# A six-stage decoder kernel: order of a weight load, a power operation behind indirect DMAs, smaller pads, and two later weight loads

**Trace summary.** The page is one execution under the profiler, slowest core; times in us unless marked ns, Lnnn a source line. Parts: engine busy times, 40 slices in busy tenths (PEclk is TensorE's granted clock), DMA queues, the critical chain, the costliest instruction groups (busy, mean ns, idle before and its releaser), DMA issues. The chain is left out here.

```text
span 3283.9 us, 58105 instructions
## 1 busy us (share of the span) xinstructions
PE 2982.5 (91%) x24902; PEld 1831.8 (56%) x24902; DVE 1140.1 (35%) x2344; ACT 831.2 (25%) x1640; POOL 472.4 (14%) x719
## 2 busy tenths in 40 slices
PE   8977999999989999999976989999969999998498
PEld 4433455555545476676754666666635555554456
DVE  3450122222222111010104566565531454545542
ACT  2212344444430011111112222222212222221130
POOL 0000000000013211111113233233320000000100
PEclk9998999999989999999996888888879999998799
DMA  2010111110013455565632000000020010100521
GB/s 82 1 39 35 42 62 52 52 36 19 26 42 101 153 187 177 183 194 172 200 101 101 2 2 2 2 2 2 2 84 19 22 36 24 36 27 9 208 108 57
DMA packets 58307, 221.87 MB, mean 68 GB/s; under 512 B 8848, under 2 KB 9969, under 8 KB 45253
## 3 DMA queue, kind: packets, MB, share of 16 engines
q1 hardware_dynamic: 45892, 193.93, 16.6%
q0 software_dynamic: 12160, 24.25, 3.9%
HBM read 170.64 MB, written 47.51 MB: 66 GB/s over the span
## 5 line engine op out<-in xcount | busy, mean ns | idle before, releaser
L880 PE MATMUL PS<-moe_rowsT,moe_wg 128*128 128x256 f32 x800 | 182.6, 381 | 28.1 <-issue 28.1
L1084 DVE TENSOR_TENSOR moe_hid<-PS,moe_sg 128x512 f32<-128x512 f32 x50 | 34.6, 691 | 491.1 <-ACT moe_sg L933 491.1
L567 ACT ACTIVATE ca_E<-PS 128x800 f32<-128x800 f32 (+1 forms) x192 | 159.7, 832 | 132.2 <-PE PS L471 130.2
L458 PE MATMUL PS<-ca_wv,ca_ctx 128*128 128x512 f32 (+1 forms) x384 | 188.6, 615 | 0.1
L880 PEld LDWEIGHTS PS<-moe_rowsT,moe_wg 128*128 128x128 f32 x800 | 150.0, 190 | 62.6 <-issue 44.4
L880 PE MATMUL PS<-moe_rowsT,moe_w 128*128 128x256 f32 x800 | 180.8, 379 | 0.0
L1862 PE MATMUL PS<-ma_wv,ma_ctx 128*128 128x512 f32 (+1 forms) x384 | 176.9, 604 | 0.8 <-DVE ma_V L1972 0.8
L892 PE MATMUL PS<-moe_w,moe_hid 128*128 128x512 f32 x400 | 175.8, 592 | 1.5 <-issue 1.5
L439 PE MATMUL PS<-ca_ctx,ca_wk 128*128 128x361 f32 x512 | 172.0, 479 | 2.4 <-DVE ca_QT L595 2.4
L1942 ACT ACTIVATE ma_E<-PS,ma_shift,ma_scale 128x800 f32<-128x800 f32 (+1 forms) x96 | 97.8, 1019 | 269.9 <-PE PS L1884 267.9
L1852 PE MATMUL PS<-ma_ctx,ma_wk 128*128 128x361 f32 x512 | 164.0, 473 | 0.7 <-ACT ma_QT L1929 0.7
(11 more groups left out here) (422 smaller groups left out, 5038.8 us busy)
## 6 DMA issues: line engine op xcount, KB each, us to landing
moe_w<-in_moe_W SPq DMA_DIRECT2D x52, 1024.0 KB, 7.2
moe_wg<-in_moe_Wg SPq DMA_DIRECT2D x26, 1024.0 KB, 4.9
slots<-ca_zero SPq DMA_DIRECT2D x10, 1320.0 KB
moe_rows<-slots SPq DMA_DIRECT2D x25, 528.0 KB, 8.1
ca_ctx<-in_ctxT SPq DMA_DIRECT2D x16, 722.0 KB
ma_ctx<-in_ctxT SPq DMA_DIRECT2D x16, 722.0 KB
homes<-X SPq DMA_DIRECT2D x32, 200.0 KB
rb_w_a<-in_L_ffn_wq SPq DMA_DIRECT2D x1, 4096.0 KB
```

The lines of the kernel that those rows point to most:

```text
L458: mm = eng.matmul(PS[0:n, proj_bank(b, 8 + m), :], ctx[:, b % 2, c, at:at + n], wv[:, c, :], start=c == 0, stop=c == C - 1)
L567: eng.activation(E[0:n, o % 2, u % 3, :, :], PS[0:n, 4:8, 0:2 * T], ACT.Exp, scale=HEAD_X ** -0.5).then_inc(s_e, 1)
L880: mm = eng.matmul(PS[:, k, o * ROWS:(o + 1) * ROWS], w[:, par, c, h * P:(h + 1) * P], rowsT[:, i % 2, c, :], start=c == 0, stop=c == C - 1)
```

**Starting point.**

| what | value |
|---|---|
| time, median of 3 runs | 3281.77 us (3278.2 to 3284.56) |
| the profiled execution | 3285.71 us, span 3283.9 us |
| PE (TensorE matmul) busy | 2982.5 us (91%) |
| PEld (weight loads) busy | 1831.8 us (56%) |
| DVE busy | 1140.1 us (35%) |
| ACT (ScalarE) busy | 831.2 us (25%) |
| POOL busy | 472.4 us (14%) |
| PE idle ahead of L415, first product of the context attention, for a load | 12.5 us |
| PE idle ahead of L912, transposes at the expert stage's end, longest | 17.2 us |
| PE idle ahead of L1254, first product of the recurrence, longest | 10.9 us |
| PE idle ahead of L2184, transposes of the gathered rows, longest | 20.1 us |

**Reference program.**

```python
x = _layernorm(x + _L0_attn_ref(...))            # untouched
x = _layernorm(x + _L0_xattn_ref(x, ctx, Wq, Wk, Wv))
x = _layernorm(x + _L0_ffn_ref(x, ...))
x = _layernorm(x + _L1_attn_ref(x, ...))
x = _layernorm(x + _L1_xattn_ref(x, ctx, mask, ...))   # untouched
x = _layernorm(x + _L1_ffn_ref(x, ...))

def _L0_xattn_ref(x, context, Wq, Wk, Wv):       # 32 heads of 16
    q, k, v = rmsnorm(heads(x @ Wq.T)), rmsnorm(heads(context @ Wk.T)), heads(context @ Wv.T)
    return softmax(q @ k.T * 16 ** -0.5) @ v     # k, v interleaved per head

def _L0_ffn_ref(x, ...):                         # shared expert + 3 of 7 routed ones
    out = expert(x, shared)
    for e in range(7):
        out += expert(x, e) * w_e                # silu(x @ w1) * (x @ wg) @ w2
    return out

def _L1_attn_ref(hidden, ...):                   # linear recurrence, 8 heads of 64
    xx = shifted - hidden
    z = tanh((hidden + xx * maa_x) @ maa_w1)
    r, k, v, g, w = projections of hidden + xx * (maa + mix(z))
    S_t = k_t v_t + w_t * S_{t-1};  out_t = r_t (u k_t v_t + S_{t-1})
    return (groupnorm(out) * g) @ W_o.T

def _L1_ffn_ref(hidden, w_router, ...):
    idx = sort(top_k(hidden @ w_router, 12))     # 12 tokens of each batch, 192 in all
    x = hidden[idx]
    h = rms_norm(x)
    q, k, v = h @ wq, h @ wk, h @ wv             # rotary by idx, causal attention over the 192
    x1 = x + attention @ wo
    processed = x1 + silu(rms_norm(x1) @ w_gate) * ... @ w_down
    return hidden with the gated rows set at idx
```

**Patch.** In the context attention the query weight and `ones_head` are issued first and waited for on a semaphore of their own, before the other loads are issued. In the expert stage and in the routed block POOL runs one `pow` of a single column, whose result is used by nothing, right behind its indirect DMAs. In the recurrence VectorE sets only the pad columns T to P (28 of 128) of R, K and U, behind the first `shifted` and no longer ahead of it, and the other engines wait for the pads where they first use them. In the routed block SyncE waits for the four gathers before it issues `wk`, `wv`, `causal` and `wo`.

```diff
@@ stage_context_attention
-        s_w, s_ones = sem("weights_in"), sem("ones_set")
+        s_wq, s_w, s_ones = sem("wq_in"), sem("weights_in"), sem("ones_set")
 @block.sync
-            for dst, src in ((wq, "L0_xattn_Wq"), (wk, "L0_xattn_WK"), (wv, "L0_xattn_WV")):
+            eng.dma_start(wq[:, :, :], g.d["L0_xattn_Wq"].rearrange("p (c n) -> p c n", c=C)).then_inc(s_wq, 16)
+            eng.dma_start(ones_head[:, :], g.d["ones_head16"]).then_inc(s_wq, 16)
+            eng.wait_ge(s_wq, 32)
+            for dst, src in ((wk, "L0_xattn_WK"), (wv, "L0_xattn_WV")):
                 eng.dma_start(dst[:, :, :], g.d[src].rearrange("p (c n) -> p c n", c=C)).then_inc(s_w, 16)
-            eng.dma_start(ones_head[:, :], g.d["ones_head16"]).then_inc(s_w, 16)
             eng.dma_start(parity[:, :], g.d["parity"]).then_inc(s_w, 16)
 @block.tensor
-            eng.wait_ge(s_w, 16 * 5)
+            eng.wait_ge(s_wq, 32)
             with eng.Fori(0, B * T // GROUP) as it:
...
                 eng.wait_ge(s_qt, it * C + C)
+            eng.wait_ge(s_w, 16 * 3)
 @block.vector
             eng.drain()
+            eng.wait_ge(s_w, 16 * 3)
@@ stage_experts
+        roused = sb("roused", [T, 1])
 @block.gpsimd
                     eng.indirect_dma_start(g.homes[:, :], bass.IndirectOffsetOnAxis(goes_ids[:, i % 2, h:h + 1], 0), back[:, i % 2, h, :], None,
                                            compute_op=ALU.add).then_inc(s_home, 16)
+            eng.tensor_tensor(roused[:, :], g.eps[0:T, 0:1], g.neg_half[0:T, 0:1], ALU.pow)
             for b in range(B):
                 inv_std(eng, g, stats[:, b % 2, 7:8], s_var, b).then_inc(s_rstd, 1)
@@ stage_recurrence
 @block.tensor
             eng.wait_ge(s_w, 16 * 7)
-            eng.wait_ge(s_init, 6)
...
             def fine(b, q):
                 h, q2, p2, i = q // 2, q % 2, b // NB % 2, b % NB
+                if b == 0 and q == 0:
+                    eng.wait_ge(s_init, 6)
 @block.scalar
             eng.wait_ge(s_w, 16 * 7)
-            eng.wait_ge(s_init, 6)
...
             def place_fine(b, h):
+                if b == 0 and h == 0:
+                    eng.wait_ge(s_init, 6)
 @block.vector
-            eng.memset(R[:, :, :, :, :], 0.0).then_inc(s_init, 1)
-            eng.memset(K[:, :, :, :, :], 0.0).then_inc(s_init, 1)
-            eng.memset(U[:, :, :, :, :], 0.0).then_inc(s_init, 1)
             eng.wait_ge(s_w, 16 * 7)
...
                 if 0 in levels:
+                    if b == 0:
+                        eng.wait_ge(s_init, 6)
...
             shifted(0)
+            for a in (R, K, U):
+                eng.memset(a[:, :, :, :, T:P], 0.0).then_inc(s_init, 1)
@@ stage_routed_block
-        ms, rms = sb("ms", [HALF, 4]), sb("rms", [HALF, 4])
+        ms, rms, roused = sb("ms", [HALF, 4]), sb("rms", [HALF, 4]), sb("roused", [HALF, 1])
 @block.sync
             eng.dma_start(w_a[:, :], g.d["L1_ffn_wq"]).then_inc(s_wa, 16)
+            for t in range(2):
+                eng.wait_ge(s_xr[t], 16)
+            eng.wait_ge(s_cs, 32)
             eng.dma_start(w_b[:, 0:C * 1024], g.d["L1_ffn_wk"]).then_inc(s_wb, 16)
             eng.dma_start(w_b[:, C * 1024:], g.d["L1_ffn_wv"]).then_inc(s_wb, 16)
             eng.dma_start(causal[:, :], g.d["causal"]).then_inc(s_cu, 16)
 @block.gpsimd
                 eng.indirect_dma_start(cs[:, t, :], None, g.d["cos_sin"][:, :], bass.IndirectOffsetOnAxis(pos_ids[:, t:t + 1], 0)).then_inc(s_cs, 16)
+            eng.tensor_tensor(roused[:, :], g.eps[0:HALF, 0:1], g.neg_half[0:HALF, 0:1], ALU.pow)
```

**After the run.** Run time stayed within half a per cent, down by 0.37%.

The changed kernel took 3271.07 us (median of 10 runs, 3261.93 to 3278.55) against 3282.38 us for the kernel before on the same chip: a ratio of 0.9963, with a 95% interval of 0.9951 to 0.9974. That is 12.1 us less (8.5 to 16.1 us). The profiled execution has a span of 3272.7 us against 3283.9 us.

What follows compares the result with a forecast made beforehand. The prediction took the kernel to be bound by TensorE, with time lost at stage seams coming off almost one for one. Its terms, 5 + 6 + 1 + 5 = 17 us off 3281.8, gave 3265 us, 8 times in 10 between 3258 and 3273.

Steps and rivals of the forecast that it cites:

- Context attention: Start of the context attention: two weights of 1024 KB each no longer load ahead of TensorE's first product; 5 us off.
- Experts: End of the expert stage: an added pow pays the 6.21 us stall early, while X is read back; 6 us off.
- Recurrence: Start of the recurrence: three memsets leave the path, but small loads bound the first input too; 1 us off, not 6.
- Routed block: Routed block: added pow pays the 7.46 us stall, gathered rows no longer behind 4 MB of weights; 5 us off.
- The slow side: Routed block: held weights push gate, up and down weights back, TensorE waits twice, some 10 us each; stall stays; about 3290 us.

**Why the prediction was right in its time, and where its steps missed.**

The forecast was 3265 us (3258 to 3273) as 5 + 6 + 1 + 5 = 17 us off four seams. Measured were 3271.07 us against 3282.38 us, ratio 0.9963 (0.9951 to 0.9974), 12.1 us less. The main cause is the order of the loads in the routed block, where the key, value and output weights now wait for four small gathers: with the held weights and the added pow there as the only edits the kernel took 10.5 us less (ratio 0.9968, 0.9955 to 0.9981), and the hold is what does it, since with the hold taken out of the changed kernel the gain shrank to 2.6 us (ratio 0.9992, 0.9982 to 1.0001) and with the added pow taken out in its place it was 9.5 us (0.9971, 0.9959 to 0.9983). The 2.6 us between 9.5 and 12.1 are not clear of noise: in the profile without the added pow the gathers themselves came 1.4 us later, and the real pow stood only 0.48 us.

**Context attention, 5 us forecast: right in the trace.** The term was two weights of 1 MB that the first product no longer waits for. TensorE's first product came 10.6 us behind the stage's first load before (247.51 against 236.92) and 5.2 us behind it after (242.29 against 237.09), so 5.4 us. The edit alone was timed at 3.9 us less (ratio 0.9988, 0.9974 to 1.0002), which holds the 5 us and also zero.

**Experts, 6 us forecast: wrong, the term is 0.** The step that failed is "a cost of the first pow behind indirect DMAs, which the added pow pays". The added pow ran right behind the last indirect DMA, at 1706.44 us, with no stall and in 1.16 us, so being the first pow there isn't what costs 6 us; the first real pow stood 6.21 us as before. It stood 6.21 us also in a kernel that held 14 of the 16 reads of X back until that pow had run, with a DMA share of 0.00 meanwhile, so the reads of X aren't it either. And without the added pow in the changed kernel the ratio was 0.9965 (0.995 to 0.9979), as with it. The row had been read by the name of the operation behind the idle time. The Trainium skill, in GPSIMD Engine Reference, section Instruction dispatch, puts the first call to a freshly loaded kernel of this engine at about 6 us with no visible instruction; the size is the same as the 6.21 us here, but the added pow's immediate start does not agree with pow being what is loaded. What the 6.21 us are stays open. One thing is common to both places where GpSimd stood for nothing that the profile shows: it lies across the `drain` that the code has between two GpSimd operations, and it is the first drain behind indirect DMAs (98 of them in the expert stage, 4 in the routed block). The added pow has no drain ahead of it. That the drain is the cause is not shown; one placed right behind the last indirect DMA wasn't tried.

**Recurrence, 1 us forecast: the limit right, the size less.** The forecast said that the small loads, not the memsets, would bound the first input. That input began 6.6 us behind the stage's first load before and 6.4 us after: the small loads bind it, as forecast, and the three memsets of 1.76 us were hidden behind them but for 0.3 us. With this edit alone the ratio was 1.0004 (0.9993 to 1.0015): it gains nothing that can be measured.

**Routed block, 5 us forecast: the direction right, about half the size, the mechanism half right.** The forecast let the gathered rows come earlier by the hold, behind an added pow that pays the stall. TensorE turned the first gathered row 33.3 us behind the stage's first product before and 21.8 us after, 11.5 us. The profile before is the slowest of its kind here: the four profiles without the hold have 31.0 to 33.3 us, the seven with it 21.8 to 23.3, so the seam is worth 11.5 us or up to about 2 us less, which fits the 10.5 us timed. The rows came 4.7 us earlier against that product (ScalarE took the first at 3073.80 before and 3068.41 after, the stages starting at 3050.09 and 3049.36), since their gathers no longer shared the DMA engines with 8 MB of weights. The rest is the stall, 7.46 us before and 0.66 after, and the failed step is that the added pow had to pay it, which put the real one at 3077. That pow paid nothing: with it and without the hold the real one stood 6.95 us, without it and with the hold 0.48 us. GpSimd was standing until its own four gathers were in: the last packet of their queue lies between 3081 and 3082 us before and its pow starts at 3082.26; between 3069 and 3070 us after, and it starts at 3070.07; and with the hold taken out again, between 3075 and 3076, and it starts at 3076.63. In all eleven profiles the pow starts 0.6 to 1.2 us behind that packet. The cosine gathers, issued last and not read by the RMS norm, so held up the whole chain. The forecast charged nothing for the held weights, and rightly: TensorE waited for no load in this stage of the trace after. The Trainium skill, in DMA: Bandwidth & Descriptors, section Queues, rings and completion order, states that each DMA engine takes its queues in turn, packet by packet; the traces agree, in that the gathers' packets came among those of the weights from 3067 to 3082 us, at a DMA share of 1.00 and more, and from 3066 to 3070 us with the later weights held, once the query weight of 4 MB was through.

**The sum, 17 us forecast, 12.1 measured.** That the time fell into the forecast range is in part luck. Two errors cancelled: 6 too much for the experts, 5.5 to 6.5 too little for the routed block. Outside the recurrence the profile after is 18.2 us shorter (2583.5 against 2601.7 us), a little more than forecast. The recurrence itself took 689.2 us against 682.2 us, at a granted clock of 0.81 against 0.82 of full speed. That stage goes up and down by itself: in eleven profiles it took 678 to 692 us, always shorter at a higher granted clock, and kernels with the same code for it differed by 11 us. The ten executions of the changed kernel alone ran from 3261.93 us at a mean granted clock of 0.938 to 3278.55 us at 0.932. The prediction had no term for it.

Whether the edit of the recurrence has a part in this is open. The five profiles with full memsets (the recurrence as before) average 682.8 us and the six with pads alone 687.9 us there, 5.1 us apart with ranges that overlap (678.2 to 687.0, 681.0 to 691.9); the timed kernels say 2 to 3 us at most in the middle (the changed kernel with the recurrence put back has a ratio of 0.9957, the edits of context attention and routed block alone 0.9954, all four edits 0.9963), and the recurrence's edit alone 1.0004, which allows anything from 2.3 us gained to 4.9 us lost. The rest of the lacking 6 us isn't told from chance by intervals of 3 to 5 us to either side.

**The slow side,** held weights arriving late for 3290 us, didn't come: outside the recurrence no kernel with the hold was longer than the same one without it.

**What to carry to other kernels.**

When small gathers that head a chain share DMA engines with megabytes of weights that are needed tens of microseconds later, let the issuing engine wait for the gathers before it issues the weights; here it was worth 10.5 us for three waits (and an added pow that took no stall away). Ask of an idle time not only which instruction stands behind it, but what lies between it and the one ahead (a drain, a wait) and what the engine has outstanding; put a copy of the suspected instruction where it costs nothing, and see whether it stalls. Where a stage's length floats by 10 us with the clock, cut the profile into that stage and the rest before a sum of seams is held against a time.

**What was not expected of the hardware.**

- GpSimd stood behind its own indirect DMAs for data that the next operation doesn't read: 6.74 to 7.46 us in four traces, 0.48 to 0.66 us in the seven where the gathers were in early.
- A fixed idle time of 6.21 us between an add and a pow of GpSimd behind 98 indirect DMAs, the same in all eleven traces, with loaded and with idle DMA engines. Its cause wasn't found.
- With the same code one stage took 681 us at a mean granted clock of 0.83 in one profile and 692 us at 0.81 in another. What makes the clock lower in one of them isn't known.
